# Two additions of the last stage moved from VectorE to GpSimd, and the stores reordered

## The edit

The two additions of batch 1 are issued by GpSimd after its last scatter, on their own semaphore, and VectorE does those of batches 0, 2 and 3. SyncE issues the stores in the order 0, 2, 1, 3 in place of 0, 1, 2, 3. The loads keep their order.

```diff
+POOL_ADDS = 1
...
-            for b in range(NB):
-                sp.wait_ge(S["final_ready"], b + 1)
+            for b in (0, 2, 1, 3):
+                if b == POOL_ADDS:
+                    sp.wait_ge(S["pool_final"], 1)
+                else:
+                    sp.wait_ge(S["final_ready"], b + 1 - int(b > POOL_ADDS))
                 sp.dma_start(out.rearrange("i s c -> (i s) c").rearrange("(n p) c -> p n c", p=TP)[:, TPB * b:TPB * b + TPB, :],
                              tiles(res, b)).then_inc(S["stored"], 16)
...
+            t = slice(TPB * POOL_ADDS, TPB * POOL_ADDS + TPB)
+            pool.wait_ge(S["bias_added"], POOL_ADDS + 1)
+            pool.wait_ge(back_in[POOL_ADDS], 16)
+            y = back_of(POOL_ADDS)
+            st.link(pool.tensor_tensor(res[:, t, :], h[:, t, :], y[:, :, 0:D], ALU.add))
+            pool.tensor_tensor(res[:, t, :], res[:, t, :], y[:, :, D:2 * D], ALU.add).then_inc(S["pool_final"], 1)
...
-            for b in range(NB):
+            for b in [b for b in range(NB) if b != POOL_ADDS]:
                 t = slice(TPB * b, TPB * b + TPB)
                 dve.wait_ge(S["bias_added"], b + 1)
                 dve.wait_ge(back_in[b], 16)
```

More of the change, by code:

```diff
@@ L474, in build @@
             x2_ready h_summed src_ready stored rope_q_ready mixed rows_doubled gm_ready gm_turned gmT_ready bias_full bias_added lam_ready square_ready pT_ready gn_mean_back gn_centred
-            gn_scaled logits_back placed gate_exp dve_step pool_step final_ready
+            gn_scaled logits_back placed gate_exp dve_step pool_step final_ready pool_final
            """.split()
```

## What the kernel has to compute

```python
ys = y[ef, posc] * (gf * keep)[:, None]
moe_out = ys.reshape(T, TOP_K, H).sum(axis=1).reshape(B, S, H)
return x + moe_out
```

## Baseline

| what | value |
|---|---|
| time, median of 3 runs | 429.88 us (429.05 to 430.77) |
| the profiled execution's own time | 430.19 us |
| its span in the profile | 428.5 us |
| VectorE busy | 229.8 us (54%) |
| GpSimd busy | 208.6 us (49%) |
| last scatter of GpSimd starts | 415.80 us |
| first load of the expert rows issued | 417.89 us |
| last of the eight additions starts | 425.49 us |

### Profiler output for the unedited kernel

The page is one execution under the profiler, slowest core; times in us unless marked ns, Lnnn a source line. Parts: engine busy times, 40 slices in busy tenths (PEclk is TensorE's granted clock), DMA queues, the critical chain, the costliest instruction groups (busy, mean ns, idle before and its releaser), DMA issues.

```text
span 428.5 us, 10292 instructions
## 1 busy us (share of the span) xinstructions
PE 325.1 (76%) x3876; PEld 280.2 (65%) x3876; DVE 229.8 (54%) x615; ACT 222.8 (52%) x640; POOL 208.6 (49%) x331
## 2 busy tenths in 40 slices
PE   7858767897958567967887673346999999999950
PEld 6536556775645546754866463226998999999940
DVE  1375986735497967894949573403232333333313
ACT  2245756777596544783668551301354555555520
POOL 3177686578530141422235765774254555555550
PEclk9997999999679665785789655555699999999995
DMA  8999712000000000000000000007688899999206
GB/s 270 363 401 273 98 39 76 2 2 1 2 2 2 2 2 2 2 2 2 2 2 3 27 7 12 11 9 163 165 278 295 315 310 317 320 316 315 97 12 165
DMA packets 25963, 50.14 MB, mean 117 GB/s; under 512 B 4116, under 2 KB 16028, under 8 KB 25786
## 3 DMA queue, kind: packets, MB, share of 16 engines
q1 hardware_dynamic: 22874, 46.96, 35.0%
q0 software_dynamic: 3040, 2.52, 2.2%
HBM read 43.97 MB, written 7.72 MB: 121 GB/s over the span
## 4 chain that ended last, share of the span: by engine, by line
PE 51%; DVE 15%; ACT 10%; POOL 10%; issue 7%; DMA 4%; another core or an unknown queue 1%; SPq 1%; POOLq 0%; DVEq 0%; ACTq 0%
PE bank L771 34%; PE scores L771 14%; ACT work L1064 5%; POOL slot_rows L722 3%; DVE mx L1293 2%; DVE stats L1230 2%; DMA work<-in_patches 2%; DVE work L1302 2%; POOL rstd L645 2%; ACT norm L1064 2%; DMA ring<-expert_rows 1%; PE bank L1014 1%; DVE mv L1233 1%; PE bank L780 1%; ACT xT L1064 1%
## 5 line engine op out<-in xcount | busy, mean ns | idle before, releaser
L1064 ACT ACTIVATE work<-scores,b1T 128x72 f32<-128x72 f32 x256 | 60.9, 322 | 76.4 <-PE scores L771 64.8
L771 PE MATMUL bank<-ring,work 128*72 128x128 f32 x512 | 99.1, 278 | 0.0
L771 PE MATMUL scores<-work,ring 128*128 128x72 f32 x512 | 92.8, 267 | 2.2 <-ACT work L1064 1.2
L763 POOL DMA_INDIRECT expert_rows<-work,put_u x64 | 59.9, 936 | 63.0 <-issue 39.2
L771 PEld LDWEIGHTS scores<-work,ring 128*128 128x128 f32 x512 | 80.6, 200 | 2.8 <-issue 1.4
L1064 ACT ACTIVATE work<-bank 128x288 f32<-128x288 f32 (+2 forms) x136 | 47.4, 375 | 54.4 <-PE bank L771 34.8
L1457 DVE TENSOR_SCALAR work<-bank,work 72x128 f32<-72x128 f32 x64 | 22.1, 347 | 73.6 <-PE bank L771 48.8
L771 PEld LDWEIGHTS bank<-ring,work 128*72 128x72 f32 x512 | 55.0, 148 | 0.2 <-issue 0.2
L643 POOL TENSOR_SCALAR rstd<-mv 96x3 f32<-96x3 f32 x32 | 9.4, 295 | 71.0 <-DVE mv L1233 70.0
L771 PE MATMUL bank<-xTp,wT 128*128 128x288 f32 x80 | 34.8, 588 | 4.9 <-ACT xTp L1064 2.6
L771 PE MATMUL bank<-wT,xTp 128*128 128x128 f32 x192 | 30.0, 321 | 2.8 <-ACT work L1064 2.6
(11 more groups left out here) (159 smaller groups left out, 602.8 us busy)
## 6 DMA issues: line engine op xcount, KB each, us to landing
ring<-in_experts SPq DMA_DIRECT2D x64, 512.0 KB
work<-in_patches SPq DMA_DIRECT2D x3, 864.0 KB, 11.5
slot_rows<-hid SPq DMA_DIRECT2D x1, 2340.0 KB, 28.5
work<-slot_rows SPq DMA_DIRECT2D x7, 292.5 KB
wT<-in_weights SPq DMA_DIRECT2D x1, 1664.0 KB, 14.8
expert_rows<-mid POOLq DMA_DIRECT2D x2, 576.0 KB, 5.1
ring<-expert_rows SPq DMA_DIRECT2D x4, 288.0 KB, 4.4
expert_rows<-work,put_u POOLq DMA_INDIRECT x64
```

The costliest lines, as they stand in the source:

```text
L763: pool.indirect_dma_start(out=ytok[:, :], out_offset=bass.IndirectOffsetOnAxis(ap=put_u[:, e:e + 1], axis=0), in_=ys[0:CAP, e % NY, :], in ...
L771: return nc.tensor.matmul(o, a, b, start=start, stop=stop)
L1064: return nc.scalar.activation(o, i, f, **kw)
```

## Expected

The prediction took the tail's chain of loads, VectorE additions and SyncE stores as the bound, with batch 2's load deciding. A saving of 0 on that path gave 430.0 us, no change, range 428.8 to 431.2 us.

## On the chip

The kernel now needs 1.0% more time.

The changed kernel takes 432.84 us (median of 18 runs) and the kernel before 429.05 us (median of 18 runs): a ratio of 1.0103, 95% interval 1.0073 to 1.0133. The ratio is taken from runs in the chip's faster state alone, and so is not quite that of the two medians. The changed kernel is slower by about 3.8 us at the medians, and the time lies above the forecast range. The profiled spans tell the same: 432.4 us against 428.5 us. The first of the eight additions starts at almost the same moment in both (421.24 us in the earlier trace rows, 421.14 us after), so the whole 3.9 us arises behind it.

The account below looks back on a forecast made before the run.

Parts of the forecast that it names:

- the forecast's starting point: In the last seven microseconds, after TensorE: expert-row loads land, VectorE adds, SyncE stores; this short chain sets the end.
- GpSimd's work was priced at its two additions: GpSimd's batch 1 pair: 2 x about 1.0 to 1.24 us, done at about 424.5 us, at most 425.0.
- nothing is gained on VectorE: Before batch 2's additions: removing batch 1's 1.1 us only lengthens VectorE's wait from 0.40 to about 1.5 us; saving 0.
- the last addition still ends at 426.04 us: VectorE's tail: after batch 2's load, two pairs of about 1.1 us each as before, ending at 426.04 us.
- this blocking: GpSimd and VectorE hinder each other around 423.8 us, holding up the last store: about 432.2 us; slower by over 0.5%: 0.05.
- the late store costs at most 0.1 to 0.3 us: Batch 1's store, now third near 425.5 us: two stores side by side may delay the last landing by 0.1 to 0.3 us.

## Looking back

### Why the prediction was wrong

The forecast was 430.0 us and no change; the kernel took 432.84 us against 429.05 us, a ratio of 1.0103.

**Main cause.** GpSimd's part of the program ends with a DRAIN that finishes about 7.5 us after GpSimd's last instruction, and the two additions moved that last instruction from 416.7 us to 424.7 us, 8.0 us later. The DRAIN had 4.0 us to spare before (it ended at 424.2 us, and the stores were in at 428.2 us); 8.0 - 4.0 = 4.0 us, against 3.9 us measured in the profiled spans. Two runs show this without the additions: a memset of 0.10 us on GpSimd, waiting for batch 1's load as the additions do, with all additions left on VectorE, took 430.71 us against 428.97 us (ratio 1.0042), and the same memset after VectorE's last addition took 433.59 us (1.0125), with GpSimd's DRAIN ending 5.4 us after the stores were in. With the changed kernel's GpSimd DMAs left out the DRAIN ended 0.1 us after GpSimd's last addition, and the end was set by SyncE again.

**The step that failed** is the forecast's starting point: that the end is set by a short chain of loads, VectorE's additions and SyncE's stores. This held for the kernel before and was carried over to the one after. GpSimd's work was priced at its two additions, done by 424.5 to 425.0 us; they did end at 424.7 us, but the engine was counted as finished there, so its closing stood in the sum at nothing, and it had 7.5 us to go. The evidence stood in the trace of before, as a DRAIN of 9103 ns on GpSimd, in the view of one line; the busy times and the chain of waits leave such instructions out.

**That nothing is gained on VectorE** was right: taking batch 1 away lengthened its wait for batch 2's load from 0.40 us to 1.42 us, and that load landed 4.98 us after its start in both traces.

**That the last addition still ends at 426.04 us** was off: it ended at 426.74 us. VectorE's addition of batch 2 took 1.39 us in place of 0.56 us, because GpSimd's second addition ran. The forecast had named this blocking as the way to a slower time, but it held the last addition back by 0.7 us only. The stores were in at 429.0 us, 0.8 us later than before, and SyncE then still waited 3.2 us for GpSimd. So it was not what made the kernel slower; without the DRAIN it would have left, as an estimate from these two ends, a loss of some 0.8 us.

**That the late store costs at most 0.1 to 0.3 us** was a guess without a working, and the runs do not contradict it: with the store order alone changed the kernel took 429.30 us against 428.97 us (ratio 1.0011, 0.9964 to 1.0058). That interval is too wide to show 0.3 us. In the traces SyncE's DRAIN started 2.8 us after the start of VectorE's last addition with the change (429.0 - 426.2), against 2.7 us before (428.2 - 425.5).

### What to carry to other kernels

An engine's last instruction need not be its end: before work is put on an engine that was finished early, look up when its closing DRAIN ends, and take the new end as the new last instruction plus the length that DRAIN has beyond it. Here an instruction on GpSimd was free only if it ended by about 420.7 us (428.2 - 7.5), which is before the first batch's rows arrive at 421.2 us, so no batch's additions had room there. When a span ends long after the last busy instruction and the last transfer (here 5.7 us and over 3 us), ask the trace for what isn't counted as busy.

### What the runs showed of the hardware that was not expected

GpSimd's closing DRAIN ended 7.4 to 7.5 us after the engine's last instruction in the six kernels in which it issues DMAs, whether that instruction was a scatter, an addition or a memset, and whether the last scatter was that instruction itself or had ended up to 9.3 us earlier (in the run whose memset waits for VectorE's last addition); without those DMAs it ended 0.1 us after. The other engines' closing DRAINs took 13 ns (SyncE) to 1125 ns (TensorE). The Trainium skill, "VectorE: DVE Perf Modes", section "The DRAIN you can't avoid", says that the DRAINs which the runtime puts around a kernel are "~12 ns constant" on all five engines. The closing DRAINs here stand on a line of the kernel itself (`with ctx:`), so that figure is no guide to them: only SyncE's 13 ns is near it, and GpSimd's took 9103 ns before and 8472 ns after.

VectorE and GpSimd held each other up: in the changed kernel VectorE's addition, begun 0.02 us after GpSimd's, ended 0.42 us after it (1.39 us in place of 0.56), and with batch 0's additions on GpSimd in place of batch 1's an addition of each engine was stretched (1.31 us on GpSimd in place of 0.99, 1.23 us on VectorE). A memset on GpSimd during one of VectorE's additions left that at 0.55 us and took 0.10 us itself. The Trainium skill, "SBUF — State Buffer", section "Who interferes with whom", has this rule: a VectorE instruction with two inputs in SBUF contends with a GpSimd instruction that reads SBUF, not with one that only writes it, and the one that comes second blocks. These traces agree with it.
